# Gated MLP: the order of the gate and linear matmuls in a block, and their signals

**Profile.** How to read it: one execution, slowest core, us unless ns; L and a number is a source line. 1 busy time by engine, 2 the same in 40 slices (tenths; PEclk the granted TensorE clock), 3 DMA queues, 4 the chain that set the end, 5 groups by cost and what they waited for, 6 DMA issues and landing times.

```text
span 5621.1 us, 104985 instructions; the slowest of 8 cores (5607.3 to 5621.1 us)
## 1 busy us (share of the span) xinstructions
PE 4972.5 (88%) x40288; PEld 2441.3 (43%) x40288; DVE 2161.0 (38%) x3216; ACT 2823.5 (50%) x3385; POOL 1086.1 (19%) x1244
## 2 busy tenths in 40 slices
PE   6999999999999984888589999995898579999995
PEld 3555555555555542444234444442444234444442
DVE  1122222122222224777432323324777433444443
ACT  3999999999999962555211111112555211111110
POOL 0000000000000004566411011004565412222211
PEclk9999999999999996999799999997999889999997
DMA  6000010100000004222572111114122472333323
GB/s 106 2 9 32 9 39 17 24 32 9 32 2 32 17 29 92 51 72 76 125 124 70 46 45 45 49 48 94 48 76 74 118 134 77 104 110 98 101 79 96
DMA packets 202181, 343.62 MB, mean 61 GB/s; under 512 B 19852, under 2 KB 65932, under 8 KB 200672
## 3 DMA queue, kind: packets, MB, share of 16 engines
q1 hardware_dynamic: 137760, 261.35, 13.9%
q0 software_dynamic: 63936, 75.56, 9.3%
HBM read 311.74 MB, written 100.66 MB: 73 GB/s over the span
## 4 chain that ended last, share of the span: by engine, by line
PE 55%; ACT 22%; DVE 7%; issue 6%; DMA 5%; POOL 3%; ACTq 1%; DVEq 0%; SPq 0%; POOLq 0%
ACT P L464 21%; PE PS L1141 11%; PE PS L1124 10%; PE PS L1126 10%; PE PS L604 5%; PE PS L254 4%; PE PS L277 3%; PE PS L292 2%; PE PS L695 2%; PE PS L629 2%; DMA out<-Y 1%; DVE DIAG L806 1%; PE PS L656 1%; DMA Y<-xE 1%; PE PS L715 1%
## 5 line engine op out<-in xcount | busy, mean ns | idle before, releaser
L464 ACT ACTIVATE P<-PS 128x1024 bf16<-128x1024 f32 x2048 | 1905.6, 1075 | 59.2 <-PE PS L277 54.4
L1124 PE MATMUL PS<-H2B,W1S 128*128 128x512 bf16 (+1 forms) x2816 | 1075.0, 382 | 57.9 <-DVE H2B L1191 37.6
L1126 PE MATMUL PS<-H2B,W1S 128*128 128x512 bf16 (+1 forms) x2816 | 1074.5, 382 | 0.0
L292 PEld LDWEIGHTS PS<-VVT,P 128*128 128x128 bf16 x16384 | 771.4, 98 | 276.4 <-issue 32.2
L292 PE MATMUL PS<-VVT,P 128*128 128x65 bf16 x16384 | 828.0, 194 | 23.4 <-DVE ATOK L406 22.9
L277 PE MATMUL PS<-QV,KV 64*128 64x512 bf16 x4096 | 805.2, 385 | 21.6 <-ACT P L464 17.5
L1271 ACT ACTIVATE GTMP<-PS,B1G 128x512 f32<-128x512 f32 x352 | 241.9, 687 | 994.9 <-PE PS L1126 994.7
L1141 PE MATMUL PS<-ACTB,W2S 128*128 128x512 bf16 (+1 forms) x2816 | 637.8, 380 | 31.1 <-DVE ACTB L1203 31.1
L1203 DVE SCALAR_TENSOR_TENSOR ACTB<-PS,B1A,GTMP 128x512 bf16<-128x512 f32 x352 | 264.0, 750 | 860.9 <-ACT GTMP L1271 860.5
L935 ACT ACTIVATE PX<-PS 128x1024 bf16<-128x1024 f32 (+3 forms) x312 | 309.5, 992 | 353.9 <-PE PS L695 336.0
L604 PE MATMUL PS<-WQKV,HT 128*128 128x512 bf16 x1536 | 375.8, 392 | 116.6 <-POOL HT L1023 108.3
(11 more groups left out here) (132 smaller groups left out, 5234.9 us busy)
## 6 DMA issues: line engine op xcount, KB each, us to landing
W1S<-w POOLq DMA_DIRECT2D x20, 1024.0 KB, 46.8
RT<-xT SPq DMA_DIRECT2D x8, 2048.0 KB, 10.0
xA<-RT SPq DMA_DIRECT2D x64, 256.0 KB, 2.2
XRW<-xA SPq DMA_DIRECT2D x8, 2048.0 KB, 8.5
xB<-XRW SPq DMA_DIRECT2D x64, 256.0 KB, 2.4
R<-xB SPq DMA_DIRECT2D x64, 256.0 KB, 2.8
xC<-R SPq DMA_DIRECT2D x64, 256.0 KB, 2.0
XRW<-xC SPq DMA_DIRECT2D x8, 2048.0 KB, 8.5
```

Of the source, the lines that this page charges most:

```text
L292: m = pe.matmul(PS[:, ab + qs * 65:ab + qs * 65 + 65], P4[kc % 4][:, g * 512 + qs * 128:g * 512 + qs * 128 + 128], VVT[p % 2][:, g * 2080 ...
L464: a.activation(P4[B % 4][:], PS[:, c0:c0 + 1024], AF.Exp, scale=1.0 / 1024.0).then_inc(p_exp, 1)
L1124: pe.matmul(PS[0:M, c0:c0 + 512], W1S[:, wa:wa + M], r, start=(mc == 0), stop=(mc == 7))
L1126: m = pe.matmul(PS[0:M, 1024 + c0:1536 + c0], W1S[:, wa + 2730:wa + 2730 + M], r, start=(mc == 0), stop=(mc == 7))
```

**Timings so far.**

| what | value |
|---|---|
| time, median of 3 (lowest to highest) | 5616.38 us (5614.31 to 5617.81) |
| profiled execution: time / span of its slowest core | 5622.69 us / 5621.1 us |
| TensorE (PE) busy | 4972.5 us, 88% of the span |
| ScalarE (ACT) busy | 2823.5 us, 50% |
| VectorE (DVE) busy | 2161.0 us, 38% |
| up matmuls (L1124, L1126) | 2816 + 2816 |
| down matmuls (L1141) | 2816 |
| PE idle before L1141, until ACTB of L1203 | 31.1 us, 16 times |
| granted clock, 4801 to 4804 us and 4804 to 4807 us | 0.67 and 0.76 |
| granted clock, 4814 to 4849 us | 1.00 |

**Computes.**

```python
h = shift_token(x)
mu = h.mean(-1, keepdims=True); var = h.var(-1, keepdims=True)
h = (h - mu) / jnp.sqrt(var + 1e-05) * lg + lb
h = h @ w1 + b1                      # 1024 -> 2 * 2730
a, g = jnp.split(h, 2, axis=-1)      # a: linear half, g: gate half
h = a * jax.nn.gelu(g, approximate=False)
x = x + h @ w2 + b2                  # 2730 -> 1024
```

**Change tried.** In `up` the eight matmuls of the gate half stand first and signal, then the eight of the linear half, which signal again. ScalarE waits for the first signal, VectorE for the second and for the GELU.

```diff
-            for mc in range(8):
-                wa = mc * 5460 + 128 * j
-                r = H2B[:, mc * 512:mc * 512 + 512]
-                pe.matmul(PS[0:M, c0:c0 + 512], W1S[:, wa:wa + M], r,
-                          start=(mc == 0), stop=(mc == 7))
-                m = pe.matmul(PS[0:M, 1024 + c0:1536 + c0], W1S[:, wa + 2730:wa + 2730 + M], r,
-                              start=(mc == 0), stop=(mc == 7))
-            m.then_inc(w1_mm, 1)
+            for half in (1, 0):
+                for mc in range(8):
+                    wa = mc * 5460 + 2730 * half + 128 * j
+                    m = pe.matmul(PS[0:M, 1024 * half + c0:1024 * half + c0 + 512],
+                                  W1S[:, wa:wa + M], H2B[:, mc * 512:mc * 512 + 512],
+                                  start=(mc == 0), stop=(mc == 7))
+                m.then_inc(w1_mm, 1)
...
         def gate(C, j):
+            v.wait_ge(w1_mm, 44 * C + 2 * j + 2)
             v.wait_ge(gelu, 22 * C + j + 1)
...
-                a.wait_ge(w1_mm, 22 * C + j + 1)
+                a.wait_ge(w1_mm, 44 * C + 2 * j + 1)
```

**Forecast.** TensorE was taken as the bound in the sixteen gated-MLP blocks, so only interruptions of its matmuls could move: 12.5 + 7 + 3 = 22.5 us off 5616.4, so 5594 us, range 5584 to 5606.

**Outcome.** The kernel needs nearly the same time, 0.23% less.

The changed kernel takes 0.9977 of the time of the kernel before (95% interval 0.9968 to 0.9986), that is about 5603.5 us against 5616.4, 12.9 us less. The lowest times are 5602.71 and 5614.31 us. The plain medians of all 20 runs each, 5631.12 us before and 5761.43 us after, can't be compared, since in many runs of every kernel shown here the cores of one die ran at a lower clock, and the ratios and times given leave those runs out.

What follows compares the result with a forecast made beforehand.

Steps and rivals of the forecast that it cites:

- First term: Gap before each of the 16 down projections: GELU runs under linear matmuls, 0.78 us less each, 12.5 us in all.
- Second term: Stalls at the fifth up step, second layer: the chain from the first GELU starts earlier; at most 10 us, 7 counted.
- Third term: Lowered clock behind the second layer's fifth-up-step stalls: shorter stalls may spare some of it, 3 us for the six.
- The forecast's own alternative: Store of Y in the second layer's stalls: other traffic sets its end, only the 12.5 us are left, 5604 us.
- The way to the slower side: Up matmuls, eight in a row into one bank: 0.226 instead of 0.216 us each, adds 56 us, 5650 us; slower 0.03.

**Why the prediction was right in the first term and wrong in the second.**

**What caused the gain.** The kernel became 12.9 us faster (ratio 0.9977, 0.9968 to 0.9986) because the GELU of the last up step in each of the 16 blocks now runs beside the linear half's matmuls, so TensorE waits only for VectorE's product of the two halves before the down projection: 31.1 us of idle time before, 18.9 after on core 3, 12.2 us less. With the gate half in front in the last up step alone the ratio was 0.9969 and the idle time the same 18.9 us; with it in all other steps it was 0.9991 (0.9963 to 1.0018, no clear change) and 31.1 us.

**First term: right.** The gaps before the 16 down projections were to shrink by 0.78 us each, 12.5 us in all. They shrank by 0.76 us, the GELU's 0.69 us and its hand-over.

**Second term: this is the step that failed.** In the second layer TensorE stalls at the fifth up step of a block, because VectorE, which also normalises a finished block between the products, waits there for one of its two Y buffers to be stored and loaded again. The forecast read these stalls as the end of a chain that starts at the block's first GELU, concluded that an earlier GELU shortens them, and counted 7 us. They did not shrink: 20.3 us before and 21.1 after on core 3, 19.6 to 26.9 us over the cores before and 20.4 to 32.0 us after. Two things stood in the way. The first tile of Y was not there earlier: in the first stalled block VectorE was done with the first product 1.4 us sooner but then waited for the load of Y, which is tied to the residuals of the block before. So the store of Y was issued only 0.55 us earlier, counted from the block's load of XC (the next block's input, 2 MB), where 1.7 us had been forecast. And that store queued behind 3 MB of loads for which the block's start is the trigger: it came through 14.59 us after the XC load was issued, 13.92 us before the change. The 8.67 us that it took in the trace before was the sign, since in the same trace the same store took 2.1 us in the last block, which loads no XC. The ceiling of this term was too high as well: it took six waits for six blocks, but one block stalled twice, and there were five. With the XC load moved into the down projection of the block before, the store took 2.80 us, the stalls fell to 5.8 us on core 3 of the changed kernel, and it ran in 5574.25 us, 28.5 us under the lowest time of the change itself (5602.71); the kernel before with the same move ran in 5589.03 us, 25.3 us under its own lowest (5614.31).

**Third term: fell with the second.** 3 us were counted for clock that shorter stalls would spare. The stalls stayed, and so did what follows them. In the changed kernel, core 3, behind the first stall (us, then busy and count of PE, PEld, DVE, ACT and POOL, granted clock, DMA share, GB/s):

```profile
4784.00:4787.00 3.00, 1.84 (x5) 0.72 (x6) 1.73 (x4) 0.00 (x0) 0.00 (x0) 0.50 0.51 175
4787.00:4790.00 3.00, 3.00 (x9) 1.03 (x7) 1.34 (x2) 0.69 (x1) 0.00 (x0) 0.50 0.55 172
4785.00:4795.00 10.00, 9.84 (x34) 3.96 (x35) 5.60 (x10) 1.38 (x2) 0.00 (x0) 0.73 0.43 143
```

After this stall of 4.64 us the granted clock is 0.50, the lower of the two levels (1.2 GHz of 2.4), for two stretches of 3 us. In the kernel before, behind the first stall of 3.87 us, it was 0.67 and 0.76 on average in two such stretches, and over 10 us:

```profile
4801.00:4811.00 10.00, 9.83 (x38) 4.15 (x39) 5.58 (x10) 1.37 (x2) 0.00 (x0) 0.83 0.43 147
```

Over the 10 us behind each stall of core 3 the clock was 0.83 five times and 1.00 once before, and 0.73, 1.00, 0.77, 0.83 and 0.83 with the change. The shortfall adds up to 8.5 us before and 8.4 us after: nothing was spared.

**The sum.** 22.5 us were forecast, 12.9 came. The forecast's own alternative, that other traffic sets the store's end and only the first term is left, named 5604 us, and that is what happened. It stood as a side remark though its evidence, a store several times slower than an undisturbed one, was in the same trace. The measured 5603.5 us lies inside the stated range of 5584 to 5606 us only because the range reaches past this alternative; that bears out the first term and neither of the other two.

**The way to the slower side: not seen.** Eight matmuls in a row into one bank were to cost 0.226 us each in the adverse case, and the kernel would have taken 5650 us. They followed each other at 0.218 us (64 in 13.94 us, the last tile of 42 channels among them), full steps of 16 in 3.45 us (0.216), as dense as the alternating ones. 0.226 us is what the down projection's matmuls take on average in both kernels (176 in 39.72 us), but not for running into one bank: their starts lie 0.216 us apart too, but for two spacings of 0.31 and 0.32 us around the tile of 42 channels that ends each run of 22.

**What to carry to other kernels.**

To find what an earlier start is worth, ask of every link behind it whether its end follows its start. The 256 KB store that took 8.67 us in one place and 2.1 us in another ended when the traffic ahead of it had ended, and starting it earlier bought nothing; look for such a spread at equal size, and move the bulk loads instead, into a stretch where nobody waits for a small transfer on the same queue. A gain at a phase's boundary may need the change in its last step only: put each signal where the first consumer can start, and count one such gap for each boundary.

**What the runs showed of the hardware that was not expected.**

- A 256 KB store of this kernel took 2.0 to 10.9 us from issue to landing on core 3 of the changed kernel, the longest ones behind 3 MB of loads in the same queue; with the 2 MB load moved away, 2.0 to 5.2 us.
- The queue is not all. With the same 3 MB in front, that store took 15.2 us on core 4 of the changed kernel and 13.3 us on core 5, whose XC loads went out 0.6 us apart; from 4771 to 4776 us these two cores moved 267 and 211 GB/s, core 3 385 GB/s. Whether one of them slows the other was not tested. Core 4 had the longest stalls inside up (32.0 us) and was the slowest core of the profiled execution.
- The stalls were worth more than their idle time: moving that load took 28.5 us off, where 15.3 us of TensorE's waits on core 3 went (21.1 to 5.8). The granted clock makes up most of the rest. Behind the stalls of the changed kernel it fell short by 8.4 us on core 3, and with the load moved it was 1.00 over the whole stretch from the second layer's first down projection to its last:

```profile
4585.40:5499.60 914.20, 900.10 (x4091) 392.35 (x4092) 406.04 (x527) 139.96 (x195) 200.80 (x220) 1.00 0.30 95
```

- The clock did not fall behind every gap. The gaps of 1.2 and 1.95 us before the down projections and two stalls of 1.53 and 2.77 us were followed by 10 us at 1.00; the stalls of 3.20 to 5.95 us on core 3, of both kernels, by 0.73 to 0.83.
